# The last store of a tile issued as two DMAs, of 120 rows and of 8 rows, in six of sixteen tiles

## The diff under test

In tiles 4, 6, 8, 10, 12 and 14 the third store (fields 15 to 24) becomes two DMAs from the same queue, one after the other: rows 0 to 119, then rows 120 to 127, with the same columns. Both add 16 to the same semaphore, so the counts that later tiles wait for are raised by one DMA for each. Bytes, columns and all other stores stay.

```diff
+    CUT, CUT_TILES = 120, range(4, TILES - 1, 2)
+
+    def cuts(t, lo):
+        return t in CUT_TILES and lo == STORES[-1][1]
+
...
     def chunk_stores(t, c):
 
-        return sum(chunk_of[lo] == c for n in range(t % 2, t, 2) for _, lo, _ in stores_of(n))
+        return sum(1 + cuts(n, lo) for n in range(t % 2, t, 2) for _, lo, _ in stores_of(n) if chunk_of[lo] == c)
...
-                    sp.dma_start(bass.AP(out.tensor, t * P * COLS + a, [[COLS, P], [1, z - a]]),
-                                 out_sb[t % 2][:, a:z]).then_inc(stored[t % 2][chunk_of[lo]], 16)
+                    for r, s in [(0, CUT), (CUT, P)] if cuts(t, lo) else [(0, P)]:
+                        sp.dma_start(bass.AP(out.tensor, (t * P + r) * COLS + a, [[COLS, s - r], [1, z - a]]),
+                                     out_sb[t % 2][r:s, a:z]).then_inc(stored[t % 2][chunk_of[lo]], 16)
```

## The program it belongs to

```python
def reference(r_x, L0_rec_W, L0_rec_b):      # (2048, 26, 32), (325, 32, 32), (325, 32)
    _I, _J = np.triu_indices(26, k=1)
    v_i = r_x[:, i_idx, :]
    v_j = r_x[:, j_idx, :]
    t = jnp.einsum('bpd,ped->bpe', v_i, W) + b[None, :, :]
    return t * v_j
```

## The kernel as it stood

| what | value |
|---|---|
| time, median of 3 runs | 260.38 us (259.76 to 261.58) |
| profiled execution, its own time | 260.4 us |
| its span in the trace | 258.7 us |
| GpSimd busy | 188.6 us (73%) |
| TensorE busy | 214.0 us (83%) |
| moved by the DMA engines | 97.68 MB, of it 85.20 MB written to HBM |
| mean DMA rate over the span | 378 GB/s |
| last store issued | at 240.9 us |

### Its profile

How to read it: one execution, slowest core, us unless ns; L and a number is a source line. 1 busy time by engine, 2 the same in 40 slices (tenths; PEclk the granted TensorE clock), 3 DMA queues, 4 the chain that set the end, 5 groups by cost and what they waited for, 6 DMA issues and landing times.

```text
span 258.7 us, 3887 instructions
## 1 busy us (share of the span) xinstructions
PE 214.0 (83%) x1308; PEld 171.7 (66%) x1308; DVE 168.7 (65%) x328; ACT 142.0 (55%) x235; POOL 188.6 (73%) x164
## 2 busy tenths in 40 slices
PE   8685759999999999999898989898989898994000
PEld 3564547777777777878786868686868686873000
DVE  4697934685867677777676767685858576776000
ACT  3785344665657575757566666666666666441000
POOL 5059483989897979797979798988989898747000
PEclk9777986999999999999999999999999999998555
DMA  6999456895999999999999999999999999999971
GB/s 259 345 410 348 188 241 206 344 411 194 420 357 444 416 424 421 450 404 428 421 447 408 417 429 418 422 426 409 425 419 424 424 424 422 427 426 423 414 324 46
DMA packets 13751, 97.68 MB, mean 378 GB/s; under 512 B 1957, under 2 KB 2597, under 8 KB 9765
## 3 DMA queue, kind: packets, MB, share of 16 engines
q1 hardware_dynamic: 13461, 97.15, 91.5%
q10 hardware_dynamic: 272, 0.31, 0.3%
HBM read 12.18 MB, written 85.20 MB: 376 GB/s over the span
## 4 chain that ended last, share of the span: by engine, by line
PE 49%; POOL 23%; issue 8%; ACT 8%; DMA 2%; POOLq 1%; DVE 0%; ACTq 0%
PE slot L465 22%; PE slot L457 18%; POOL out_sb L237 11%; PE turned L449 9%; POOL x_parts L227 8%; ACT t_sb L303 6%; POOL W_stack L219 3%; DMA out_sb<-in_L_rec_W_dram 2%; ACT W_stack L276 1%; POOLq L106 1%; ACT x_stack L295 1%; DVE x_parts L364 0%; ACT x_parts L287 0%; ACTq L268 0%; POOLq L236 0%
## 5 line engine op out<-in xcount | busy, mean ns | idle before, releaser
L379 DVE TENSOR_TENSOR out_sb<-slot,x_sb 128x544 f32<-128x544 f32 (+19 forms) x308 | 154.0, 555 | 63.7 <-PE slot L465 59.6
L465 PE MATMUL slot<-W_stack,x_stack 128*128 128x512 f32 (+15 forms) x560 | 143.8, 368 | 3.5 <-POOL W_stack L219 3.5
L237 POOL TENSOR_TENSOR out_sb<-t_sb,x_sb 128x768 f32<-128x768 f32 (+2 forms) x92 | 116.4, 1287 | 36.0 <-ACT t_sb L303 35.9
L449 PE MATMUL turned<-ident_r,x_parts 128*128 128x128 f32 x400 | 108.6, 341 | 16.2 <-POOL x_parts L227 9.9
L457 PE MATMUL slot<-bias_rows,ones 128*128 128x512 bf16 x336 | 115.9, 394 | 1.1 <-DVE out_sb L379 0.8
L465 PEld LDWEIGHTS slot<-W_stack,x_stack 128*128 128x128 f32 x560 | 99.6, 197 | 15.9 <-issue 4.2
L449 PEld LDWEIGHTS turned<-ident_r,x_parts 128*128 128x128 f32 x400 | 79.9, 205 | 23.6 <-ACT x_stack L295 17.1
L295 ACT ACTIVATE x_stack<-turned 128x512 fp32r<-128x512 f32 (+1 forms) x112 | 59.8, 551 | 63.8 <-PE turned L449 63.8
L227 POOL TENSOR_TENSOR x_parts<-x_sb,x_parts 128x448 fp32r<-128x448 f32 (+2 forms) x60 | 62.3, 1050 | 11.7 <-ACT x_parts L287 11.6
L303 ACT ACTIVATE t_sb<-slot 128x1024 f32<-128x1024 f32 x46 | 47.2, 1025 | 25.3 <-PE slot L465 23.4
L457 PEld LDWEIGHTS slot<-bias_rows,ones 128*128 128x128 bf16 x336 | 32.3, 98 | 20.7 <-DVE out_sb L379 2.1
(11 more groups left out here) (13 smaller groups left out, 3.9 us busy)
## 6 DMA issues: line engine op xcount, KB each, us to landing
out_dram<-out_sb SPq DMA_DIRECT2D x13, 2816.0 KB, 14.2
out_dram<-out_sb SPq DMA_DIRECT2D x13, 1504.0 KB, 14.3
out_dram<-out_sb SPq DMA_DIRECT2D x13, 880.0 KB, 16.1
x_sb<-in_r_x_dram SPq DMA_DIRECT2D x16, 416.0 KB, 12.3
out_dram<-out_sb SPq DMA_DIRECT2D x2, 1280.0 KB, 7.9
out_dram<-out_sb SPq DMA_DIRECT2D x3, 784.0 KB, 4.1
out_dram<-out_sb SPq DMA_DIRECT2D x3, 720.0 KB, 4.4
out_dram<-out_sb SPq DMA_DIRECT2D x3, 624.0 KB, 4.8
```

The source lines that it names most:

```text
L237: last = nc.gpsimd.tensor_tensor(out_sb[t % 2][:, a:a + w], t_sb[n % 2][:, at:at + w], x_sb[t % RING][:, i + 1:F, :].rearrange("p f d -> p ...
L379: last = nc.vector.tensor_tensor(out_sb[t % 2][:, a:a + w], slot[(t * NU + u) % SLOTS][:, at:at + w], x_sb[t % RING][:, i + 1:F, :].rearra ...
L449: done = nc.tensor.matmul(turned[j % T_BANKS][:, at:at + P], x_parts[t % 2][:, i, :, :].rearrange("p r d -> p (r d)"), ident_r[:, :], star ...
L465: done = nc.tensor.matmul(slot[(t * NU + u) % SLOTS][:, a:z], x_stack[t % 2][:, place[i] * P:(place[i] + 1) * P], W_stack[:, unit_at[u] + ...
```

## Timing with the edit

The kernel now needs 5.4% more time.

The change makes the kernel slower: 275.27 us, the median of four runs (273.41 to 277.55), against 260.68 us (259.76 to 261.58), a ratio of 1.0536 with a 95% interval of 1.0461 to 1.0612. The forecast was 258.8 us, with a range from 256.8 to 262.0.

The account below looks back on a forecast made before the run. The prediction took the slowest DMA engine, finishing the last stores, to set the time. Likeliest was 260.4 - 1.3, rounded down a little for the better case (2.9 us earlier): 258.8 us, range 256.8 to 262.0.

Parts of the forecast that it names:

- the end is set by stores and not by compute: At the kernel's end, from 240 to 249 us, no compute engine works while all 16 DMA engines do, at 412 GB/s.
- 120 rows go eight to each of 15 engines, and eight rows one to each of eight: In the six cut stores: one engine loses 48 rows, 12.8 us, and eight engines gain six rows, 1.6 us.
- a row of 7,040 bytes takes 0.27 us wherever it is put: In the 880 KB third stores: a row takes 0.27 us at 26.3 GB/s for each engine.
- 1.3 to 2.9 us are gained if the engine that the 120-row store leaves out is the one that ends last: At the end: 2.9 us earlier if the next engines gain no rows, 1.3 if one does; relieved straggler six in ten.
- the worst case is 262.0 us, with six rows more on the engine that ends last: At the end: straggler is one of eight engines gaining rows, 260.4 + 1.6 = 262.0 us; slower by over 1% 0.08.
- six more issues cost nothing: At the kernel's end, where stores set the time: the six added small issues cost nothing.
- the waits for stores are too short to matter: VectorE's waits for stores, 1.6 us in all, are too short to add much.

Follow-up runs that it names:

- The bursts: Kernel before the change, with seven bursts of stores added after its last store landed, each waited for, 7,040 bytes of a row; its time is not compared.

## Review

### Why the prediction was wrong

The forecast was 258.8 us, in a range of 256.8 to 262.0; the kernel took 275.27 us. **The main cause is that a store of only some of the rows, above all the piece of rows 0 to 119, can move the same bytes at a lower rate: each row takes longer, on DMA engines that look just as busy, and how much longer depends on which rows the store holds.** With the 120-row DMA alone in those six tiles, and rows 120 to 127 not stored at all, the kernel took 273.24 us against 260.5: 12.7 us, where the whole change cost 14.6. That the engines get in each other's way at the ports of SBUF is the likely reason; it is argued at the end of this part.

- **That the end is set by stores and not by compute** was right. In both kernels no compute engine works while the DMA engines drain, from 240 us before and from about 250 us after. This is also why the loss shows: before the change the DMA engines were at a share near 1.0 and 421 GB/s, with nothing to spare.
- **That 120 rows go eight to each of 15 engines, and eight rows one to each of eight,** is consistent with the runs. The store queue has 42 packets more, seven for each cut. In a burst by themselves stores of 120 rows settled at a DMA share of 0.93, 15 engines of sixteen, and stores of eight rows at 0.48, eight engines. The Trainium skill, "DMA: Bandwidth & Descriptors", "Why a DMA increments its semaphore by 16 and not by 1", has this division, with one completion for each engine that takes part. The packet count agrees, as 15 + 8 - 16 is seven.
- **That a row of 7,040 bytes takes 0.27 us wherever it is put** is the step that failed. The forecast took the 26.3 GB/s that an engine has while whole stores run and applied it to stores of other rows, with no term for slower packets. In stores by themselves a row took 0.27 us in stores of all 128 rows and of rows 32 to 95, but 0.54 us in stores of rows 0 to 63 (207 GB/s against 407, though both are 64 rows of one size) and 1.07 us in stores of eight rows. The 120-row stores began at 211 GB/s against 426 for 128 rows; in the first of five a row took 0.44 us on average, 1.4 us more for an engine's eight rows, an estimate of 8 us for six such stores. In the kernel itself the rows of 7,040 bytes took 36.6 us of each engine after the change against 29.7 before: 6.9 of the 9.4 us that an average engine worked longer.
- **That 1.3 to 2.9 us are gained if the engine that the 120-row store leaves out is the one that ends last** shows no sign in the runs. With the 120-row DMA alone, where one engine should have 48 rows less and none has more, two or three engines worked on for about ten microseconds after the others had stopped. Which engine lags the trace doesn't say, so whether the gain was there beneath the loss is open.
- **That the worst case is 262.0 us, with six rows more on the engine that ends last,** named the right direction for the wrong reason. Cut at row 64, which puts no more rows on any engine, the kernel still took 270.53 us. The rival that was needed was the same change with slower packets. The lower end of the range, 256.8 us, is not reached by the forecast's own terms (260.4 - 2.9 = 257.5).
- **That six more issues cost nothing** was nearly right. The same six stores cut by columns, with all 128 rows in both halves, took 262.04 us, 1.0034 times before (1.0005 to 1.0063).
- **That the waits for stores are too short to matter** was true of before, 1.6 us, but they don't stay so: after the change VectorE waited 13.2 us for stores between 60 and 250 us. A backlog in a full queue comes back as waits of the producers.

The mean doesn't explain all of the time. With the 120-row DMA alone an average engine worked 5.7 us longer while the span grew by 11.2; the rest is mostly uneven loss, as some engines end much later than others. Cut at row 64 the two agree, 7.2 and 7.6 us.

A kernel that cut the six stores in three, rows 32 to 95 together and the two outer quarters apart, took 264.76 us. It has more pieces than the cut at row 64 and loses 1.5% in place of 3.3%, so the rows that a piece holds decide, and not the number of pieces. The map of rows to ports in the Trainium skill, "SBUF — State Buffer", "Door 1: The DMA port swizzle", orders these cases as they came out. It also gives a mechanism for the 120 rows: if each of 15 engines takes eight rows in a run, then at one time they all read rows behind eight of the ports. No run here shows which engine reads which row when, so that last part stays an inference. The bursts moved their targets in HBM together with their rows in SBUF; that the SBUF side alone decides was not separated. Two things speak for it: the burst of rows 0 to 63 ran at 206 GB/s into one tile of the output and at 208 into the next, 5.3 MB further on, and rows 0 to 7 and rows 120 to 127, far apart in both, gave the same 52 and 51 GB/s.

### What to carry to other kernels

Before rows are moved between the DMA engines, the question is not only how many rows each engine gets but which rows are read at one time: a store of all 128 rows ran at 426 GB/s, one of rows 0 to 63 at half of that. A store that must be issued in pieces is better cut by columns (0.3% here) than by rows (1.5 to 5% here). A busy share of 1.0 says nothing of the rate; the GB/s beside it have to be read too.

### What the runs showed that was not expected

- The DMA engines count as fully busy while their packets are slow: 207 GB/s at a share of 0.99, where 407 GB/s had 0.98.
- Stores of 120 rows one behind the other recover by themselves, from 211 to 391 GB/s within some six microseconds, and stores of 112 rows from 310 to 349 GB/s, while stores of 64 rows stay at 207 GB/s for 20 us.
- Eight rows on eight engines are no faster than two engines at full rate would be: 51 GB/s, against 2 x 26.3 = 53. Six more engines bought nothing.
- In the bursts a row took 0.27 us in stores of rows 32 to 95, 0.54 us in stores of rows 0 to 63 and 1.07 us in stores of eight rows: one, two and four times the same duration.
- The loss can be uneven. With the 120-row stores alone, the DMA share was 0.19 at 258 us and still 0.10 at 267 us.
